# A graph-attention kernel: a wait ahead of five low halves on GpSimd, and a reordered last iteration

### What does this kernel compute?

```python
for l in range(3):
    si = x @ attn_w[l, :d]
    sj = x @ attn_w[l, d:]
    scores = si[:, :, None] + sj[:, None, :] + attn_b[l]
    scores = jnp.where(scores >= 0, scores, 0.2 * scores)
    scores = jnp.where(mask, scores, -jnp.inf)
    attn = jax.nn.softmax(scores, axis=-1)
    agg = jnp.einsum('bij,bjd->bid', attn, x)
    h = layernorm(x + agg, g1[l], beta1[l])
    ff = jax.nn.gelu(h @ W1[l] + b1[l], approximate=False) @ W2[l] + b2[l]
    x = layernorm(h + ff, g2[l], beta2[l])
out = _layernorm(x0 + x, axis=-1)      # x0: the input x
```

### What does the change do?

GpSimd waits for the row bias of unit w + 2 (`s_cb` at w + 3) ahead of `x_low(w)` for w = 6 to 10, as it does from unit 11 on. In the last iteration VectorE runs `gl(47, 7)` ahead of the statistics of unit 46 instead of behind them. TensorE finishes the last two columns of the projection by halves of the unit, so that the first half of the sum is signalled before the second is begun. GpSimd moves `skip_shift(47)` up, adds the row beta2 of units 46 and 47 to the input (`row_beside_x0`) rather than to the result, and leaves out `new_x_shift(46)`. The second half of unit 47 is normalised by VectorE from mean and reciprocal deviation; GpSimd's two multiplications for its bias fall away.

```diff
--- before.py
+++ after.py
@@ -214,6 +214,7 @@
         s_veo = sem("s_veo")
         s_rso = sem("s_rso")
         s_nmo = sem("s_nmo")
+        s_firstn = sem("s_firstn")
         s_lastn = sem("s_lastn")
         s_lasto = sem("s_lasto")
 
@@ -446,7 +447,7 @@
                 step(u)
             w = U - 1
             for g in range(G):
-                sp.wait_ge(s_lastn, g + 1)
+                sp.wait_ge(s_firstn if g == 0 else s_lastn, 1)
                 sp.dma_start(out_d[w - LAST0][:, g, :, :], stage[w % 2][:, g * R:(g + 1) * R, :]).then_inc(s_lasto, 16)
             sp.wait_ge(s_out[w % 2], 16 * (PL // 2 - 1))
             sp.wait_ge(s_out[1 - w % 2], 16 * (PL // 2))
@@ -721,15 +722,15 @@
                     pe.wait_ge(s_whi, 2 * L)
                 iteration(u, u + 2 < U, u + 4 < U)
             project(U - 1, 5)
-            project(U - 1, 6)
-            q = FC * (U - 1) + FC - 1
-            pe.wait_ge(s_glo, q + 1)
-            for t in range(T):
-                for i, (a, b) in enumerate(((g_hi, w2_hi), (g_hi, w2_lo), (g_lo, w2_hi))):
-                    mm = pe.matmul(f2_bank[:, t, :], a[q % 3][:, t * P:(t + 1) * P], b[:, L - 1, FC - 1, :],
-                                   start=False, stop=(i == 2), skip_group_check=True)
-                if t % R == R - 1:
-                    mm.then_inc(s_half, 1)
+            for g in range(G):
+                for c in (FC - 2, FC - 1):
+                    q = FC * (U - 1) + c
+                    pe.wait_ge(s_glo, q + 1)
+                    for t in range(g * R, (g + 1) * R):
+                        for i, (a, b) in enumerate(((g_hi, w2_hi), (g_hi, w2_lo), (g_lo, w2_hi))):
+                            mm = pe.matmul(f2_bank[:, t, :], a[q % 3][:, t * P:(t + 1) * P], b[:, L - 1, c, :],
+                                           start=False, stop=(c == FC - 1 and i == 2), skip_group_check=True)
+                mm.then_inc(s_half, 1)
 
 
         @block.scalar
@@ -1051,12 +1052,11 @@
                 iteration(u, u + 1 < U, u + 3 < U, layer(u - 2) == L - 1, w2_beside(u))
             final_norm(U - 2)
             o = stage[(U - 1) % 2]
-            for g in range(G):
-                act.wait_ge(s_nmo, g + 1)
-                for t in range(g * R, (g + 1) * R):
-                    a = act.activation(o[:, t, :], o[:, t, :], ACT.Identity, bias=nmr[2][:, t:t + 1],
-                                       scale=rs[2][:, t:t + 1])
-                a.then_inc(s_lastn, 1)
+            act.wait_ge(s_nmo, 1)
+            for t in range(R):
+                a = act.activation(o[:, t, :], o[:, t, :], ACT.Identity, bias=nmr[2][:, t:t + 1],
+                                   scale=rs[2][:, t:t + 1])
+            a.then_inc(s_firstn, 1)
 
 
         @block.vector
@@ -1483,9 +1483,11 @@
                 gl(u, 6)
                 if agg_:
                     layer_norm1_stats(u + 2)
-                if fin_:
+                if fin_ and u < U - 1:
                     final_stats(u - 1)
                 gl(u, 7)
+                if u == U - 1:
+                    final_stats(u - 1)
                 if exp_:
                     denominator(u + 3)
                 if front:
@@ -1528,7 +1530,7 @@
 
             def last_scale(g):
                 dve.wait_ge(s_rst, g + 1)
-                dve.wait_ge(s_xt, 1)
+                dve.wait_ge(s_xt, 2)
                 dve.wait_ge(s_qt, R * (g + 1))
                 for t in range(g * R, (g + 1) * R):
                     dve.scalar_tensor_tensor(o[:, t, :], z[:, t, :], rs[1][:, t:t + 1], o[:, t, :],
@@ -1542,12 +1544,20 @@
                     v = dve.bn_aggr(mv[2][:, t, :], bs[2][:, t, :])
                 v.then_inc(s_mvo, 1)
 
+            def last_normalise(g):
+                dve.wait_ge(s_rso, g + 1)
+                for t in range(g * R, (g + 1) * R):
+                    v = dve.tensor_scalar(o[:, t, :], o[:, t, :], mv[2][:, t, 0:1], rs[2][:, t:t + 1],
+                                          ALU.subtract, ALU.mult)
+                v.then_inc(s_lastn, 1)
+
             last_sum(0)
             last_sum(1)
             last_centre(0)
             last_scale(0)
             last_centre(1)
             last_scale(1)
+            last_normalise(1)
 
 
         @block.gpsimd
@@ -1671,6 +1681,7 @@
             skip_shift(4)
             rstd(0, 5)
             rstd(1, 2)
+            pool.wait_ge(s_cb, 9)
             x_low(6)
             new_x_scale(2)
             new_x_shift(0)
@@ -1678,6 +1689,7 @@
             skip_scale(5)
             rstd(0, 6)
             rstd(1, 3)
+            pool.wait_ge(s_cb, 10)
             x_low(7)
             skip_shift(5)
             new_x_shift(2)
@@ -1685,6 +1697,7 @@
             skip_scale(6)
             skip_shift(6)
             rstd(0, 7)
+            pool.wait_ge(s_cb, 11)
             x_low(8)
             skip_scale(7)
             skip_shift(7)
@@ -1692,6 +1705,7 @@
             new_x_shift(3)
             new_x_scale(4)
             split_w2_low(2)
+            pool.wait_ge(s_cb, 12)
             x_low(9)
             rstd(0, 8)
             rstd(1, 5)
@@ -1701,8 +1715,18 @@
             rstd(1, 6)
             new_x_scale(6)
             rstd(0, 9)
+            pool.wait_ge(s_cb, 13)
             x_low(10)
             new_x_shift(6)
+
+            def row_beside_x0(v):
+                pool.wait_ge(s_x0[v % 2], 16 * ((v - LAST0) // 2 + 1))
+                in_halves(stage[v % 2][:], stage[v % 2][:], across(beta2_row, L - 1), ALU.add).then_inc(s_xt, 1)
+
+            def last_final_sum(v):
+                pool.wait_ge(s_xa1, v + 1)
+                pool.wait_ge(s_xt, 1)
+                in_halves(stage[v % 2][:], x_home(v), stage[v % 2][:], ALU.add).then_inc(s_fin, 1)
 
             def iteration(u, agg_, exp_, dots_, fin_, split):
                 skip_scale(u)
@@ -1723,15 +1747,21 @@
                 if exp_:
                     x_low(u + 3)
 
-            for u in range(8, U):
+            for u in range(8, U - 1):
                 iteration(u, u + 2 < U, u + 3 < U, u + 5 < U, layer(u - 1) == L - 1, w2_beside(u))
-            o = stage[(U - 1) % 2]
-            pool.wait_ge(s_x0[(U - 1) % 2], 16 * (PL // 2))
-            in_halves(o[:], o[:], across(beta2_row, L - 1), ALU.add).then_inc(s_xt, 1)
+            skip_scale(U - 1)
+            skip_shift(U - 1)
+            rstd(1, U - 2)
+            row_beside_x0(U - 2)
+            new_x_scale(U - 2)
+            last_final_sum(U - 2)
+            row_beside_x0(U - 1)
+            rstd(2, U - 2 - LAST0)
             for g in range(G):
                 last_rstd(1, g, s_mvt, s_vet, s_rst)
-            for g in range(G):
-                last_bias(g)
+            last_bias(0)
+            pool.wait_ge(s_mvo, G)
+            last_rstd(2, 1, s_mvo, s_veo, s_rso)
 
 
 _INS = ['x', 'adj', 'L0_gnn_attn_w', 'L0_gnn_attn_b', 'L0_gnn_W1', 'L0_gnn_b1', 'L0_gnn_W2', 'L0_gnn_b2',
```

### What did one profiled run look like?

How to read it: one execution, slowest core, us unless ns; L and a number is a source line. 1 busy time by engine, 2 the same in 40 slices (tenths; PEclk the granted TensorE clock), 3 DMA queues, 4 the chain that set the end, 5 groups by cost and what they waited for, 6 DMA issues and landing times.

```text
span 1213.2 us, 25136 instructions
## 1 busy us (share of the span) xinstructions
PE 1176.3 (97%) x8353; PEld 830.9 (68%) x8353; DVE 1012.9 (83%) x3326; ACT 1018.6 (84%) x1846; POOL 858.4 (71%) x882
## 2 busy tenths in 40 slices
PE   5999999999999999999999999999999999999994
PEld 4776666667767676777777767777676777677663
DVE  7799998998977888788878878887888888887755
ACT  4799987788888888888888888888999999999663
POOL 1646585887676666657666766676788989987876
PEclk9799999999999999999999999999999999999998
DMA  8976354244322223233222223323343444444421
GB/s 252 235 184 157 75 130 114 62 113 88 60 62 55 54 62 54 53 54 62 54 52 54 62 59 52 60 59 65 76 97 88 105 105 96 88 108 100 108 60 63
DMA packets 248749, 107.16 MB, mean 88 GB/s; under 512 B 204936, under 2 KB 240812, under 8 KB 248620
## 3 DMA queue, kind: packets, MB, share of 16 engines
q1 hardware_dynamic: 248620, 105.57, 39.4%
HBM read 42.62 MB, written 12.58 MB: 45 GB/s over the span
## 4 chain that ended last, share of the span: by engine, by line
PE 88%; DVE 5%; issue 2%; ACT 2%; POOL 2%; DMA 1%; SPq 0%; ACTq 0%; DVEq 0%; POOLq 0%
PE f_bank L490 38%; PE f_bank L502 37%; PE xb L477 10%; PE s_bank L463 2%; DVE junk L1079 1%; POOL x_store L1574 1%; PE xb L517 1%; DVE x_store L1192 1%; DVE mask L1090 1%; DVE g_lo L1181 1%; DMA stage<-in_adj 1%; DVE bs L1160 0%; ACT e L751 0%; ACT g_hi L793 0%; DMA pt_lo<-p_lo 0%
## 5 line engine op out<-in xcount | busy, mean ns | idle before, releaser
L502 PE MATMUL f_bank<-w_hi,g_hi 128*128 128x256 bf16 x1532 | 417.6, 273 | 0.5
L502 PE MATMUL f_bank<-w_hi,g_lo 128*128 128x256 bf16 x1532 | 417.6, 273 | 0.0
L502 PE MATMUL f_bank<-w_lo,g_hi 128*128 128x256 bf16 x1532 | 417.6, 273 | 0.0
L1181 DVE TENSOR_TENSOR g_lo<-f_bank,g_hi 128x512 bf16<-128x512 f32 x384 | 261.3, 681 | 86.6 <-ACT g_hi L793 86.0
L785 ACT ACTIVATE f_bank<-f_bank,cols 128x512 f32<-128x512 f32 x384 | 252.5, 657 | 95.2 <-PE f_bank L490 94.4
L490 PE MATMUL f_bank<-nt_hi,w_hi 128*128 128x512 f16 x768 | 291.8, 380 | 5.8 <-DVE g_lo L1181 4.1
L490 PE MATMUL f_bank<-nt_lo,w_hi 128*128 128x512 f16 x768 | 291.6, 380 | 0.0
L490 PE MATMUL f_bank<-nt_hi,w_lo 128*128 128x512 f16 x768 | 291.6, 380 | 0.0
L793 ACT ACTIVATE g_hi<-f_bank 128x512 bf16<-128x512 f32 x384 | 226.7, 593 | 55.0 <-PE f_bank L502 52.3
L1574 POOL TENSOR_TENSOR x_store<-x_store,g_row 128x512 f32<-128x512 f32 x94 | 155.1, 1671 | 124.7 <-DVE x_store L1192 124.7
L502 PEld LDWEIGHTS f_bank<-w_hi,g_hi 128*128 128x128 bf16 x1532 | 149.8, 98 | 55.5 <-issue 2.7
(11 more groups left out here) (85 smaller groups left out, 2032.3 us busy)
## 6 DMA issues: line engine op xcount, KB each, us to landing
x_store<-in_x SPq DMA_DIRECT2D x16, 512.0 KB, 4.6
stage<-in_adj SPq DMA_DIRECT2D x16, 512.0 KB, 5.0
mask<-mask_store SPq DMA_DIRECT2D x32, 256.0 KB, 2.9
stage<-in_x SPq DMA_DIRECT2D x16, 512.0 KB, 3.9
out<-stage SPq DMA_DIRECT2D x15, 512.0 KB, 3.2
x_store<-in_L_gnn_W SPq DMA_DIRECT2D x6, 1024.0 KB, 7.2
mask_store<-mask SPq DMA_DIRECT2D x16, 256.0 KB, 2.9
pt_hi<-p_hi SPq DMA_TRANSPOSE x48, 3.0
```

Source lines behind the costliest of these rows:

```text
L502: mm = pe.matmul(f2_bank[:, t, :], a[q % 3][:, t * P:(t + 1) * P], b[:, l, c, :], start=(c == 0 and i == 0 and t % 2 == 0), stop=(c == FC ...
L1181: dve.tensor_tensor(g_lo[q % 3][:], f1_bank[q % NB1][:], g_hi[q % 3][:], ALU.subtract)\
```

### How long did it take before?

| what | value |
|---|---|
| time, median of 3 runs (lowest, highest) | 1213.88 us (1213.3, 1214.42) |
| profiled execution: time, span of the core | 1215.14 us, 1213.2 us |
| busy share of the span: TensorE, VectorE, ScalarE, GpSimd | 97%, 83%, 84%, 71% |
| share of the chain that ended last: TensorE, VectorE, GpSimd, ScalarE | 88%, 5%, 2%, 2% |
| mean granted TensorE clock | 0.989 |
| GpSimd, `x_store` plus a row, one half of a unit, mean | 1268 ns |

### What was expected?

The prediction took TensorE to be starved at the kernel's two ends, head and tail. It summed 1213.9 - 2.7 (head) - 2.7 (tail) = 1208.5 us, 8 times in 10 between 1205.0 and 1211.8.

### Faster or slower?

The edit saved 0.69% of the run time.

The changed kernel takes 1205.72 us (median; 1204.75 to 1205.92) against 1213.66 us measured beside it: a ratio of 0.9931, 95% interval 0.9915 to 0.9946, so some 8 us. The profiled spans differ by 9.4 us (1213.2 and 1203.8). The first 0.8 us of that lie ahead of the first changed instruction (the low half of unit 5 starts at 115.95 us before and at 115.13 after), and are put to no cause here.

The account below looks back on a forecast made before the run.

Parts of the forecast that it names:

- the low half of unit 7 clashes with VectorE's set: Head: four VectorE normalisations take 4.88 us beside GpSimd's low half, against 1.37 otherwise; the wait makes the set short.
- TensorE pays for it: Head, 15 us stretch: TensorE idle 2.4 us at a granted clock of 0.89, worth at most 4 us together.
- the head: Early units, where GpSimd's waits are added: claimed 2.7 us gained, not the whole of at most 4 us.
- upper bound: Head, the 15 us stretch: TensorE's idle time and lowered clock together worth at most 4 us.
- the clashes of units 6 and 8: Head: smaller clashes at these units go too; no size given.
- New clashes: Head: other operations of GpSimd slide into new clashes; no separate size, head counted at 2.7 us.
- GpSimd's final sum of unit 46: Tail: comes about 2.5 us earlier, as skip_shift moves into idle time and one row addition leaves the path.
- The tail: End of the program: sum of unit 47 starts 2.0 us earlier, last half saves about 0.7; 2.7 us in all.
- The other side: Head: GpSimd's delayed work hits later VectorE sets or holds up aggregations, costing 6 us, about 1217 us; slower 0.04.

### Why was the prediction right, and which term it sized wrongly?

The main cause: ahead of the change, GpSimd's low half of unit 7 (the float32 x less its rounded high half) and the work behind it ran beside four VectorE normalisations, and stretched them from 1.4 to 4.9 us and the row bias behind them from 0.2 to 1.2 us. VectorE's next low half of the GELU output came that much later, and TensorE stood waiting for it. A wait on GpSimd that kept the two apart, alone, took 4.1 us off the time (1210.29 us beside 1214.39, ratio 0.9968, 0.9957 to 0.9979).

GpSimd does such an operation in two halves of the unit. In the trace before, each of the four normalisations ended some 0.15 us behind the end of a GpSimd half; the first two, with the halves of the low half:

```profile
169.17 1.15 POOL L1574 TENSOR_TENSOR x_lo<-x_store,x_hi 128x512 bf16<-128x512 f32 x1
169.31 1.17 DVE L1192 TENSOR_SCALAR x_store<-x_store,mv,rs 128x256 f32<-128x256 f32 x1
170.28 1.20 POOL L1574 TENSOR_TENSOR x_lo<-x_store,x_hi 128x512 bf16<-128x512 f32 x1
170.39 1.25 DVE L1192 TENSOR_SCALAR x_store<-x_store,mv,rs 128x256 f32<-128x256 f32 x1
```

- **That the low half of unit 7 clashes with VectorE's set, and that the wait ends it: right.** The set took 4.88 us before and 1.38 after. With the wait in place, four constant subtractions of the same size, put on GpSimd beside the set, brought it back to 4.26 us; five powers on 128x4, which kept GpSimd busy for 5.21 us, left it at 1.38 us. That each normalisation ended just behind a GpSimd half agrees with the Trainium skill, SBUF — State Buffer, section "Who interferes with whom": VectorE and GpSimd share a pair of ports, which a tensor_scalar in a two-port mode holds for the whole instruction, and the engine that comes second blocks until the first is done. No row names the mode that the set ran in. That the holder's whole duration counts was seen for large operands here, not for the powers.
- **That TensorE pays for it: right.** Between 165 and 180 us TensorE was busy for 12.59 of 15 us, waiting 2.4 us for that low half of the GELU output, at a granted clock of 0.89, which lies between its two levels of 1.2 and 2.4 GHz as a mean; after the change for all 15 us at 1.00. That VectorE's time is the cause, and not the order of GpSimd's results, was shown by delaying VectorE by 4.34 us of other work while GpSimd's low half stayed right behind the set: 1214.23 us beside 1214.32, against 1210.12 us for the same kernel without the delay. TensorE then waited 2.9 us, for VectorE's low half of the GELU output alone.
- **The size of the head, the five waits, 2.7 us: too small.** These waits alone took 1208.98 us beside 1214.39, and shortened the trace between the first wait and the last iteration by 5.67 us. The prediction had read 4 us off the stretch from 165 to 180 us (2.4 us idle, and 0.11 of 15 us for the clock, 1.6 us) as an upper bound and then cut it, because other work of GpSimd would slide into new clashes. With the wait of unit 7 alone that part of the trace was 4.27 us shorter, where traces with the same head differ by up to 0.45 us: the bound was the value, and nothing was given back; the clashes of units 6 and 8, which the prediction named without a price, added 1.4 us. The waits of units 9 and 10 held nothing back: no idle time stands ahead of their low halves.
- **New clashes: they came, and cost nothing on the path.** GpSimd's low half of unit 7 itself now takes 3.26 us instead of 2.32, without a wait of TensorE for it, and in the last iteration GpSimd's row addition stretches a VectorE set from 1.37 to 2.35 us. GpSimd's final sum of unit 46 therefore ended 1.6 us earlier, relative to ScalarE's last high half of the GELU output, and not 2.5 as forecast. VectorE needed it only after the last low half, which waits for the high half anyway.
- **The tail, the reordered end of the program, 2.7 us: right in size, and in its steps but for GpSimd's sum, which came 1.6 us earlier and not 2.5.** Between the start of the last high half on ScalarE and the end of the span the trace got 2.82 us shorter. The sum of unit 47 starts 2.16 us earlier (forecast: 2.0), and the rest, with two small GpSimd operations and ScalarE's half gone, gave 0.66 us (forecast: 0.7). How the 2.16 us divide between the two steps, the low half first and GpSimd's shorter path to the statistics, is open in part. With the low half put back behind the statistics, 2.27 of 2.88 us stayed, 1.58 of them from the shorter path; so the low half's new place added 0.6 us. Without the shorter path it was not run; by the trace before it could have given some 1.6 us, an estimate, so the two overlap.
- **The sum.** Forecast were 5.4 us. 5.7 and 2.8 us, read from the traces, make 8.5 us; measured were 7.9 us, ratio 0.9931 (0.9915 to 0.9946), which spans 6.6 to 10.3 us. The forecast fell short in the head, and the measured 1205.72 us lies near the lower end of the range, 1205.0. The two parts add up because they lie at either end of a long middle in which TensorE waits for nothing: between 300 and 1160 us no wait of TensorE is in either trace, and it is busy for 859.7 of these 860 us.
- **The other side, GpSimd too late: it exists, but not at these waits.** With 5.21 us of other GpSimd work ahead of it the low half of unit 7 came so late that TensorE waited 2.3 us for it, and the time was 1213.01 us. With the waits and no added work TensorE never waited for a low half of x.

### What carries over to other kernels?

When an operation of VectorE takes a multiple of its usual time, look at what GpSimd ran in the same microseconds: a wait that keeps the two apart can be free on GpSimd and worth the whole stretch on VectorE. Price the clash by what the starved engine loses in that stretch, idle time and granted clock together, and do not discount it for clashes that may come elsewhere without pointing to one on the path. An experiment that adds work to provoke a clash also delays what stands behind that work; delaying the victim instead, with operations that clash with nothing, tells the two apart.

### What did the runs show of the hardware?

- VectorE's statistics (one tensor input) don't clash with GpSimd's subtractions: 13 of them beside the low half of unit 7 took 4.34 us, 0.33 us each, and the low half 2.27 us. The Trainium skill, SBUF — State Buffer, section "Who interferes with whom", states that a VectorE instruction with at most one SBUF input, outside the two-port modes, doesn't contend with GpSimd; the run agrees.
- VectorE's node products (x times the attention weights, two tensors read) do: one took 1.38 us beside the low half of unit 6 in the kernel before, and 0.42 us when that low half waited.
- The blocked engine can be either one: the low half of unit 7 took 3.26 us where it started 0.4 us ahead of VectorE's split of W1 (two tensors read), and 2.27 us beside the statistics. The split took 1.81 us there, and 1.27 us beside the powers.
